# Second head group's maxima moved from the attention core into the FFN's down projection

## The edit

For batches 1 to 3 the second group's maxima are made in the down projection of the batch before, one or two units after each product from the fourth on, in banks 3, 4 and 5. Only their turning and splitting stays in the core, behind the first head. The core of these batches makes the scores of all 16 heads one after the other, and from head 5 on one piece of a PV block, or a turn, follows each head. VectorE takes the reductions between its updates of x. Batch 0 is left as it was; the loops are rotated by one half so that it can be.

```diff
+DOWN_BANKS = (3, 4, 5)
 # ScalarE, a_core
+                first = isinstance(b, int) and b == 0
                 for h in range(H0):
-                    if h == HG:
-                        max_parts(b, 1)
+                    if first and h == HG:
+                        max_parts(b, 1, 7)
+                    if not first and h == 1:
+                        max_parts(b, 1, 6)
...
 # VectorE, in the FFN
+                def while_down(t):
+                    if t == 0:
+                        head_maxima(b + 1, 1, DOWN_BANKS, 0, 7)
+                        max_resid(b + 1, 0, 0)
+                        head_maxima(b + 1, 1, DOWN_BANKS, 7, 20)
+                    if t == 2:
+                        head_maxima(b + 1, 1, DOWN_BANKS, 20, 32)
+                        max_resid(b + 1, 1, 6)
+
...
 # TensorE, a_core: what was there stays for batch 0; for the others
+                else:
+                    for h in range(H0):
+                        km_scores(h)
+                        if h == 0:
+                            pe.wait_ge(s["b_x"], NT * (b - 1) + 3)
+                            turn_max(b, 1, 6)
+                        if h == 5:
+                            pe.wait_ge(s["a_vc"], 2 * b + 2)
+                            pe.wait_ge(s["a_m2"], 2 * b + 2)
+                            pe.wait_ge(s["b_x"], NT * b + 1)
+                        if h >= 5:
+                            n, at = (h - 5) // 4, (h - 5) % 4
+                            if at == 0:
+                                pv(n, [0])
+                            elif at == 1:
+                                pv(n, [1])
+                            elif at == 2:
+                                pv(n, [2, 3])
+                            else:
+                                turn(n)
                 turn(2)
...
 # TensorE, in the FFN; ffn_down calls it after each of its 32 products
-                    ffn_down(b, 8, wdown, gT, "b", lambda: turn_max(b + 1, 0))
+                    def while_down(k):
+
+                        if k == 3:
+                            pe.wait_ge(s["b_gt"], 8 * b + 8)
+                        if k == 4:
+                            turn_max(b + 1, 0, 0)
+                        if k >= 3:
+                            max_units(b + 1, 1, DOWN_BANKS, (k - 3) * 32 // 29, (k - 2) * 32 // 29)
+
+                    ffn_down(b, 8, wdown, gT, "b", while_down)
```

More of the change, by code:

```diff
@@ L369, in _ @@
                 sp.dma_start(rows_d[j * P:(j + 1) * P, :], zero_rows).then_inc(s["zfill"], 16)
+            max_rows(0, 1)
             with sp.Fori(0, B - 1) as b:
-                max_rows(b, 1)
                 stack(b + 1)
                 max_rows(b + 1, 0)
-            max_rows(B - 1, 1)
+                max_rows(b + 1, 1)
             sp.wait_ge(s["a_x"], 1 + TILES)
@@ L477, in _ @@
             residual_bias(0, NT)
+            third_max_part(0, 1)
             with pool.Fori(0, B - 1) as b:
-                third_max_part(b, 1)
                 ln_pool(2 * b + 1)
@@ L483, in _ @@
                 third_max_part(b + 1, 0)
-            third_max_part(B - 1, 1)
+                third_max_part(b + 1, 1)
             ln_pool(2 * B - 1)
@@ L586, in qk_part, with max_parts @@
                     ac.copy(parts[:, i, 1, :], resid[:, i, :]).then_inc(s["a_p2"], 1)
-            def max_parts(b, g):
-                bank = (0, 7)[g]
+            def max_parts(b, g, bank):
                 act.wait_ge(s["a_mT"], 2 * b + g + 1)
@@ L640, in _ @@
                 ac.copy(high, raw).then_inc(s["w_high"], 1)
-            max_parts(0, 0)
+            max_parts(0, 0, 0)
             act.wait_ge(s["rows_kept"], 64)
             act.wait_ge(s["modT_done"], 6)
-            with act.Fori(0, B - 1) as b:
-                a_core(b, True)
+            a_core(0, True)
+            with act.Fori(0, B - 2) as b:
                 b_all(b)
-                max_parts(b + 1, 0)
+                max_parts(b + 1, 0, 0)
+                a_core(b + 1, True)
+            b_all(B - 2)
+            max_parts(B - 1, 0, 0)
             a_core(B - 1, False)
@@ L815, in ffn_dve @@
             def ffn_dve(b, nf, gbuf, sgbuf, k, gate0, n_ln=None, ln_tile=None, between=None, after_up=None,
-                        ahead={}, batch=None):
+                        ahead={}, batch=None, between_down=None):
                 batch = b if batch is None else batch
@@ L839, in ffn_dve @@
                 for t in range(NT):
+                    if between_down is not None:
+                        between_down(t)
                     dve.wait_ge(s[k + "_o"], 2 * b + t // 2 + 1)
@@ L900, in head_maxima, with max_resid @@
                         .then_inc(s["a_max"], 1)
-            def max_resid(b, g):
+            def max_resid(b, g, bank):
                 dve.wait_ge(s["a_m1"], 2 * b + g + 1)
-                v.tensor_tensor(mres[0:32, g, :], ps[0:32, (0, 7)[g], 0:P], mparts[0:32, g, 0, :], ALU.subtract)\
+                v.tensor_tensor(mres[0:32, g, :], ps[0:32, bank, 0:P], mparts[0:32, g, 0, :], ALU.subtract)\
                     .then_inc(s["a_m2"], 1)
             def a_core(b, more):
-                head_maxima(b, 1, (6, 7), 0, 32)
-                max_resid(b, 1)
+                if isinstance(b, int) and b == 0:
+                    head_maxima(b, 1, (6, 7), 0, 32)
+                    max_resid(b, 1, 7)
                 if more:
@@ L951, in _, with b_and_maxima @@
             head_maxima(0, 0, (0, 1, 4, 5), 0, 32)
-            max_resid(0, 0)
-            with dve.Fori(0, B - 1) as b:
-                a_core(b, True)
+            max_resid(0, 0, 0)
+            def b_and_maxima(b):
                 ln_stats(2 * b + 2, b * NT)
@@ L962, in _ @@
                 lower_part(s["b_h"], b, h0_hi, h0_lo)
-                ffn_dve(b, 8, gT, sgT, "b", G0 + 1, between=lambda u0, u1: head_maxima(b + 1, 0, (0, 1), u0, u1),
-                        after_up=lambda: max_resid(b + 1, 0))
+                def while_down(t):
[6 more added lines that the diff above has]
+                        max_resid(b + 1, 1, 6)
+                ffn_dve(b, 8, gT, sgT, "b", G0 + 1, between=lambda u0, u1: head_maxima(b + 1, 0, (0, 1), u0, u1),
+                        between_down=while_down)
+            a_core(0, True)
+            with dve.Fori(0, B - 2) as b:
+                b_and_maxima(b)
+                a_core(b + 1, True)
+            b_and_maxima(B - 2)
             a_core(B - 1, False)
@@ L1289, in ffn_up, with ffn_down @@
                                 between(4 * f + 2 * i + (m + 1) // (n // 2) - 1)
-            def ffn_down(b, nf, dw, gbuf, k, after_first=None):
+            def ffn_down(b, nf, dw, gbuf, k, between=None):
                 pe.wait_ge(s[k + "_gt"], nf * b + nf - 1)
@@ L1298, in ffn_down @@
                                   dw[:, f, :], start=(f == 0), stop=(f == nf - 1))
[L1299 to L1302, removed]
+                        if t % 2 == 1 and f == nf - 1:
+                            last.then_inc(s[k + "_o"], 1)
+                        if between is not None:
+                            between(nf * t + f)
             def mod_columns(layer, chunks_of_mod):
@@ L1361, in max_units, with turn_max, pv @@
                         .then_inc(s["a_s1"], 1)
-            def turn_max(b, g):
+            def turn_max(b, g, bank):
                 pe.wait_ge(s["a_max"], 64 * b + 32 * g + 32)
-                tr(ps[0:32, (0, 7)[g], 0:P], rowmax[:, HG * g:HG * g + HG, :].rearrange("p h t -> p (h t)"),
+                tr(ps[0:32, bank, 0:P], rowmax[:, HG * g:HG * g + HG, :].rearrange("p h t -> p (h t)"),
                    ident[:, :]).then_inc(s["a_mT"], 1)
             def a_core(b, more):
[L1369 to L1374, removed]
+                def pv(n, tiles=range(NT)):
+                    if tiles[0] == 0:
+                        pe.wait_ge(s["a_exp"], H0 * b + 4 * n + 4)
+                        if n >= 1:
+                            pe.wait_ge(s["a_oT"], 4 * b + n)
+                    for kt in tiles:
                         for j in range(4):
@@ L1379, in pv @@
                                       start=(kt == 0), stop=(kt == NT - 1))
-                    last.then_inc(s["a_pv"], 1)
+                    if tiles[-1] == NT - 1:
+                        last.then_inc(s["a_pv"], 1)
                 def turn(n):
@@ L1407, in km_scores @@
                             between(i)
[L1409 to L1425, removed]
+                if isinstance(b, int) and b == 0:
+                    km_scores(0)
+                    pe.wait_ge(s["a_vc"], 2 * b + 2)
+                    max_units(b, 1, (6, 7), 0, 4)
+                    for h in range(1, HG):
+                        km_scores(h, lambda i, h=h: max_units(b, 1, (6, 7), 4 * h + i, 4 * h + i + 1))
+                    turn_max(b, 1, 7)
+                    pv(0)
+                    pv(1)
+                    for h in range(HG, H0):
+                        km_scores(h)
+                        if h == HG:
```

(23 more changed lines are left out.)

## The computation

```python
h = _layernorm(x, axis=-1) * (1 + ca) + sa
q = (h @ Wq).reshape(b, s, H, D).transpose(0, 2, 1, 3)      # k, v alike
scores = jnp.einsum('bhqd,bhkd->bhqk', q, k)
scores = jnp.where(causal, scores, NEG) + slopes * (j - i)
w = jax.nn.softmax(scores / jnp.sqrt(D), axis=-1)
ctx = jnp.einsum('bhqk,bhkd->bqhd', w, v).reshape(b, s, e)
x = x + ga * (ctx @ Wo + bo)
h = _layernorm(x, axis=-1) * (1 + cb) + sb
x = x + gb * ((silu(h @ w_gate.T) * (h @ w_up.T)) @ w_down.T)
```

## The kernel as it stood

| what | value |
|---|---|
| time, median of 3 runs | 1108.25 us (1105.48 to 1109.41) |
| profiled execution: time, span | 1108.69 us, 1106.8 us |
| TensorE matmul busy | 982.0 us, 89% of the span |
| VectorE, ScalarE, GpSimd busy | 549.4, 374.3, 186.2 us |
| chain that ended last | 72% TensorE, 12% VectorE, 5% ScalarE |
| maxima: reductions on VectorE | 256, 119.8 us busy, mean 489 ns |
| exponentials on ScalarE | 64, 77.5 us busy, mean 1236 ns |

### Profiler output for the unedited kernel

One profiled execution on the slowest core, in us unless ns is written; L12 is line 12 of the kernel. 1 busy time (PEld: TensorE's weight loads), 2 busy tenths in 40 slices (PEclk: granted clock), 3 DMA queues, 4 the chain that ended last, 5 costly groups with the idle time before them and its releaser, 6 DMA issues.

```text
span 1106.8 us, 16534 instructions
## 1 busy us (share of the span) xinstructions
PE 982.0 (89%) x5743; PEld 675.1 (61%) x5744; DVE 549.4 (50%) x1423; ACT 374.3 (34%) x673; POOL 186.2 (17%) x169
## 2 busy tenths in 40 slices
PE   6779998999899986989899899988999999999980
PEld 4245574557455644858777677776876556566650
DVE  2663647464746443534745755564564452322334
ACT  2245313531442252324534543552463211111110
POOL 3041100110020000013203402401420032000015
PEclk9889899999999997989999999999999999999995
DMA  7971800270045004100000000000031911111105
GB/s 215 202 227 26 90 2 1 32 81 1 1 54 60 1 2 152 76 11 1 1 1 1 19 0 0 19 0 0 0 134 45 389 57 52 39 47 47 47 30 152
DMA packets 45122, 64.03 MB, mean 58 GB/s; under 512 B 7206, under 2 KB 37802, under 8 KB 44566
## 3 DMA queue, kind: packets, MB, share of 16 engines
q1 hardware_dynamic: 42444, 56.31, 21.4%
q0 software_dynamic: 2640, 7.21, 2.0%
HBM read 38.90 MB, written 11.83 MB: 46 GB/s over the span
## 4 chain that ended last, share of the span: by engine, by line
PE 72%; DVE 12%; issue 6%; ACT 5%; POOL 2%; DMA 1%; DVEq 0%; SPq 0%; POOLq 0%; ACTq 0%
PE ps L1284 14%; PE ps L1569 9%; PE ps L1297 8%; PE ps L1743 7%; PE ps L1659 5%; PE ps L1760 4%; PE ps L1358 3%; PE ps L1377 3%; DVE arena L899 3%; PE ps L1557 2%; PE ps L1624 2%; PE ps L1401 2%; PE ps L1257 2%; PE ps L1336 2%; ACT arena L686 1%
## 5 line engine op out<-in xcount | busy, mean ns | idle before, releaser
L899 DVE TENSOR_REDUCE arena<-ps 128x1 f32<-128x512 f32 (+3 forms) x256 | 119.8, 489 | 52.6 <-PE ps L1360 46.6
L1569 PE MATMUL ps<-arena_parts,gates_bc_parts 128*128 128x512 f32 x384 | 109.6, 407 | 4.3 <-DVE arena L1024 3.8
L602 ACT ACTIVATE arena<-ps 128x1280 f32<-128x1280 f32 x64 | 77.5, 1236 | 96.6 <-PE ps L1403 96.1
L509 POOL TENSOR_TENSOR rnorm<-ssq,minus_half 128x8 f32<-128x8 f32 x32 | 52.7, 1646 | 245.0 <-DVE ssq L1017 245.0
L1358 PE MATMUL ps<-arena 99*128 99x512 bf16 (+3 forms) x256 | 81.1, 326 | 13.9 <-DVE arena L899 9.5
L1284 PE MATMUL ps<-arena_parts,gates_bc_parts 128*128 128x512 f32 x256 | 86.6, 428 | 2.3 <-ACT arena_parts L559 1.9
L808 DVE SCALAR_TENSOR_TENSOR utmp<-ps,gates_bc 128x256 f32<-128x256 f32 x64 | 27.0, 422 | 118.5 <-PE ps L1659 57.2
L1569 PEld LDWEIGHTS ps<-arena_parts,gates_bc_parts 128*128 128x128 f32 x384 | 69.8, 189 | 24.9 <-DVE arena L1024 9.3
L1743 PE MATMUL ps<-arena,gates_bc 128*128 x184 | 82.9, 593 | 0.5 <-ACT gates_bc L757 0.5
L1401 PE MATMUL ps<-arena 102*128 102x512 bf16 (+3 forms) x256 | 66.3, 305 | 7.5 <-DMA arena<-arena 4.6
L1014 DVE TENSOR_REDUCE ssq<-arena 128x8 f32<-128x1024 f32 x32 | 39.0, 1219 | 56.0 <-ACT arena L686 55.5
(11 more groups left out here) (200 smaller groups left out, 1903.8 us busy)
## 6 DMA issues: line engine op xcount, KB each, us to landing
arena<-arena SPq DMA_DIRECT2D x96, 128.0 KB, 6.3
arena<-in_gu SPq DMA_DIRECT2D x8, 1024.0 KB, 13.9
WA<-in_dn SPq DMA_DIRECT2D x8, 512.0 KB, 12.2
routed_rows<-arena SPq DMA_DIRECT2D x23, 128.0 KB, 2.8
gates_bc<-routed_rows SPq DMA_DIRECT2D x23, 128.0 KB, 2.0
routed_out<-gates_bc POOLq DMA_DIRECT2D x23, 128.0 KB, 2.0
x_all<-in_x SPq DMA_DIRECT2D x4, 512.0 KB, 8.3
arena<-in_wkv SPq DMA_DIRECT2D x1, 2048.0 KB
```

Of the source, the lines that this page charges most:

```text
L509: gp.tensor_tensor(rnorm[:, u % 2, :], ssq[:, u % 2, :], minus_half[:, :], ALU.pow)\
L602: ac.activation(probs[:, h % 8, :], banks(3 * (h % 2), 3)[:, 0:KM], ACT.Exp, scale=float(D0) ** -0.5).then_inc(s["a_exp"], 1)
L899: v.reduce_max(rowmax[:, h:h + 1, qt], ps[:, banks_of[u % len(banks_of)], 0:(qt + 1) * P], AX_X)\
L1569: last = mm(ps[:, bank + half, :], h[:, c, t * P:(t + 1) * P], w[:, c, col + half * 512:col + half * 512 + 512], start=(i == 0), stop=(i = ...
```

## Forecast, written ahead of the run

TensorE was taken to set the pace in the first layer. Per batch, 12.2 us saved in the core against 9 to 10 us more in the down projection gave about 8 us over three batches: 1,100 us, range 1,090 to 1,109.

## Timing with the edit

The kernel now needs 0.55% less time.

The changed kernel takes 1101.38 us (median of 4 runs, 1100.07 to 1102.98) against 1107.92 us of the kernel before (now the median of 4 runs): a ratio of 0.9945, 95% interval 0.9926 to 0.9965, or about 6.5 us less. The profiled execution has a span of 1098.1 us, against 1106.8 us.

What follows compares the result with a forecast made beforehand.

Steps and rivals of the forecast that it cites:

- balance: Core stretch against down projection: a net 2 to 3 us per batch, for three batches, about 8 us.
- The first part: Start of the core: first five heads at ScalarE's pace, maxima's split in between, about 7.8 us until the sixth score ends.
- switching and waits: Core from the sixth score on: estimated 1 us on top of TensorE's 15.7 us of work.
- VectorE's reductions fit in: Down projection: VectorE's 32 maxima of about half a microsecond fit into the longer stage.
- The way to a slower kernel that was named: Switching 3 us more, a unit 0.4 us: a batch loses 3 us, kernel about 1,117 us; chance of slower 0.10.

## Looking back

### Why the prediction was right

The forecast was 1,100 us, faster, from a balance of 2 to 3 us per batch for three batches: about 12.2 us saved in the core against 9 to 10 us paid in the down projection. The kernel measured 1101.38 us, against 1107.92 us before.

**Main cause.** The change made the kernel faster because PV work now runs between the scores of a core, while ScalarE takes exponentials; moving the second group's maxima out of the core is what frees the bank and the order for that, and it does not pay much by itself. With the maxima moved but the core in its old order (eight heads, two whole PV blocks, eight heads) the kernel took 1106.19 us, 1.4 us less than before: the core's stretch fell from 36.7 to 26.67 us per batch, but the down projection grew by 8.8 us. With the new order the kernel took 1101.38 us, 6.5 us less. In the old order ScalarE stood idle for 5.30 us around the two blocks. The new order without the move was not run; in the kernel before, bank 6, which PV uses, is taken by the maxima until head 7, so it could not be had as it stands.

**The core, forecast 36.7 to about 24.5 us, measured 25.79 us.** The first part was right: five heads at ScalarE's pace were to end with the sixth score at 7.8 us, and the first PV piece started 181.86 - 174.51 = 7.35 us after the first score. From there TensorE was given 15.7 us of work and an estimated 1 us for switching and waits; it took 200.30 - 181.86 = 18.44 us, so that switching and waits came to 2.7 us. This is the term that was too small. The rows show its parts: three blocks in pieces take 2.58 us each instead of 2.29 us (0.9 us together); each of the ten heads in between takes 0.88 us to the next start instead of 0.79 us (0.9 us together; eight stand before a PV piece, and two before a turn that VectorE's copy releases only then); the third turn waits 0.81 us for VectorE's copy; and the two other turns take 0.50 instead of 0.44 us. With the blocks kept whole, each in the place of its first piece, the stretch took 24.63 us, close to the forecast.

PV matmuls use 32 columns of the array each (128*32 in the rows), the scores all 128. The Trainium skill, "TensorEngine Tiling (Array Packing)", section Key Properties, says that changing the tiling mode drains TensorE. The trace agrees that the change costs time: about 0.09 us on the way into a piece, and 0.14 us more for each of the two cuts of a block (2.58 - 2.29 = 0.29 us). On the way in, the first piece starts 0.15 us after the last score matmul (181.71 to 181.86 us); a turn, which is float32 like PV but uses all 128 columns, starts 0.06 us after it in the kernel before (193.51 to 193.57 us), so it is not the change of type. What the 0.14 us consist of is not shown.

**The down projection, forecast 9 to 10 us more, measured 8.8 us more.** A unit (the two matmuls of one maximum) was put at 0.32 us from the up projection, and cost 0.28 us, its weight loads and the one 0.82 us wait for VectorE included. That VectorE's reductions fit in was right: it is busy for 17.1 of 22.8 us. With products and reductions of the moved maxima left out, the stage went back to 13.98 us with the core unchanged, so no part of the price stands in the core. That kernel took 1071.17 us, 3.7 us less than the down projections account for; in its profiled execution the up projections took 3.05 us less, with a granted clock of 1.00 instead of 0.95 in batches 0 and 1, and whether the moved maxima have a part in that stays open.

**The balance** of the two stages was 10.9 - 8.8 = 2.1 us per batch, at the lower end of the 2 to 3 us forecast. That the time came so close is in part luck: the core saved 1.3 us per batch less than forecast, and the units, which were 0.2 to 1.2 us per batch cheaper, and 1.25 us in the last batch, told below, gave part of it back. The way to a slower kernel that was named, 3 us more for switching together with 0.4 us per unit, did not come about: switching and waits were 1.7 us over their estimate, and a unit 0.28 us. Its sum was also rounded in its favour: 32 units of 0.4 us are 12.8 us against 9.2 us saved, a loss of 3.6 and not 3 us per batch, or about 1,119 us.

**What was not seen.** In the last batch, which has no work of a next batch to fill in, the stage after the third turn fell from 20.74 to 19.49 us, because the last exponentials no longer lag behind the scores: they ended at 417.5 us before, after the third turn's start at 415.7 us, and end at 408.9 us now, ahead of it at 409.2 us. With the core in its old order, and with whole PV blocks between the heads, it was 20.73 us. And the maxima's removal from the core was taken for the gain as much as the new order; the forecast did not split the two, and the split is 1.4 against about 5 us in the runs, 2.7 against 4.6 us in the stages.

### What to carry to other kernels

Moving work from a stage that waits into one that is dense on the same engine costs its full time there: here 8.8 us per batch were paid to shorten a core by 10.0 us, and by 10.9 us with its new order. Price the emptied stage with its new order, since the move alone was worth little (1.4 us of 1107.6); and where two engines take turns in blocks, spread one's blocks between the other's units first and cut them smaller only if an engine still starves, for here two cuts cost 0.29 us per block.

### What was not expected of the hardware

The granted clock moved more between executions than some of the terms in question. An up projection of batches 0 to 2 took 32.4 to 32.8 us at a granted clock of 1.00, 34.0 to 34.1 us at 0.95 and 35.1 to 35.2 us at 0.90. In the changed kernel's batch 1 it looks like this (TensorE alone: window, length, busy us and count, granted clock, DMA share, GB/s):

```profile
222.00:225.00 3.00, 1.45 (x7) 1.00 0.42 88
225.00:226.00 1.00, 0.97 (x5) 1.00 1.11 149
226.00:228.00 2.00, 2.00 (x7) 0.51 1.17 123
228.00:229.00 1.00, 1.00 (x5) 0.50 1.19 125
229.00:232.00 3.00, 3.00 (x15) 0.93 1.17 123
```

TensorE had been busy for 1.45 of 3 us, held up by waits of 0.9, 0.6 and 0.8 us around the start of the stage; then the clock fell to the lower of its two levels, 1.2 GHz, and came back. The kernel before has similar waits in its batch 1 (0.4, 0.6 and 0.8 us) and no dip there, but one in batch 0. The four up projections sum to 126.5 us before, 126.1 us after, 129.8 us with the old order of the core, 126.6 us with whole blocks and 123.1 us without the moved maxima. These are single profiled executions. The mean granted clock of every run is on record: 0.967 to 0.973 for the kernel before, 0.967 or 0.968 in the four runs of the changed kernel, 0.963 to 0.969 with the old order, and without the moved maxima 0.971 in three runs and 0.965 in the fourth, which took 1075.24 us instead of 1070.61 to 1071.61 us. So the same kernel shows both, and some of the differences seem to go with the kernels; which part belongs to them and which to chance was not settled, and no cause above rests on it.
